# Selective scan: B spread by fp32 products, y summed on TensorE and copied by ScalarE, preparation two states forward

## The chip, the cores and the metric

The kernel runs on one core of one Trainium2 chip. It is one program of several layers on an activation of 8192 positions by 128 channels. The time is the device time of one execution in microseconds (us), lower is better. Engines are named TensorE (PE in the rows; PEld is its weight load), VectorE (DVE), ScalarE (ACT), GpSimd (POOL) and SyncE (SP).

## What is computed

The change lies in the first layer, a two-dimensional selective scan. Cut to what matters here:

```python
x_hwwh = jnp.stack([x_flat, x_t], axis=1)                        # rows first, columns first
xs = jnp.concatenate([x_hwwh, jnp.flip(x_hwwh, axis=-1)], axis=1)  # and both backwards: K = 4
x_dbl = jnp.einsum('bkdl,kcd->bkcl', xs, x_proj_w)
dts, Bs, Cs = jnp.split(x_dbl, [DT_RANK, DT_RANK + D_STATE], axis=2)
dts = jnp.einsum('bkrl,kdr->bkdl', dts, dt_w)
...
delta = jax.nn.softplus(dts + dt_bias[None, :, :, None])
def step(h, inp):                     # over the 4096 positions
    d_t, x_t, B_t, C_t = inp
    dA = jnp.exp(d_t[..., None] * As)
    h = dA * h + (d_t * x_t)[..., None] * B_t[:, :, None, :]
    y = jnp.einsum('bkdn,bkn->bkd', h, C_t)
    return (h, y)
...
return ys + Ds[None, :, :, None] * xs  # the four directions are then added
```

There are 2 images, 4 directions k, 256 channels (2 halves of 128 partitions), 16 states n and 4096 positions, which are cut into 8 chunks of 512.

## The kernel before

`scan_layer` runs, for each of the 2 images, a convolution, `selective_scan` and a gated output. `selective_scan` works through 4 x 8 = 32 chunks, one after the other; `t` is the chunk's number, `s` its parity. Every engine has its own instruction list, written by the same skeleton `pieces`: `work(k, c, t, s, before, after)` goes through the 16 states of chunk `t`, and in the step of state `n` it also issues `prepare(n, ...)`, the piece of the preparation of chunk `t + 1` that is due there. The lists run in order on their engines; semaphores join them. The numbers in `prepare` (`if n == 4`) are thus the order written by hand.

The work on one state:

- ScalarE makes `da = exp(delta * a)` for each half (line 476) into one PSUM bank a half, and saves the last column of h (`save`, line 467).
- The product u * B (`dbx`) is made by VectorE for ten states (`DVE_N`, line 552) and by GpSimd for six (`POOL_N`, line 607). VectorE's B rows are spread over the partitions by TensorE into `ps_b` (line 386), GpSimd's by DMA.
- VectorE runs the recurrence, one scan instruction a half (line 580), into one of 4 buffers `h`.
- GpSimd multiplies h by C in place (line 619). It waits for the saved column.
- TensorE adds h into `ps_y` with an identity matrix (`add_y`, line 394), 3 states (`LAG`) behind in its list. The scan of state n + 4 waits for this sum, since it takes the same buffer `h`.

At the end of a chunk `ps_y` holds its y. VectorE adds it to `y` in SBUF (`y_add`, line 542) in the step of state 3 of the next chunk; TensorE's sum of state 0 waits for that.

The preparation: TensorE projects xc (`n == 0`, line 366) into `ps_p`; ScalarE copies the B and C rows out, which SyncE stores to HBM and loads back spread (`n == 1`). B for TensorE's spread is split into three bf16 parts stacked on 96 partitions, high, middle and low (lines 432, 436, 437 on ScalarE; the two subtractions 513 and 516 on VectorE). The step sizes follow: a product with `dtw` (`n == 4`, line 372), Abs and Relu (5, 6), Exp (7), Ln and Square (8) on ScalarE, four VectorE instructions (9, 10, 11; lines 523 to 535), and u = delta * xc on GpSimd (`n == 12`, line 596), which VectorE awaits before the first product of the next chunk.

Directions 0 and 2 read and write `xc` and `y` along rows, 1 and 3 along columns, through a view (`piece`) whose inner stride is 64 elements. `y` begins as xc times the sum of D, set by VectorE (line 503) at the start of the scan. The selection table `sel` is loaded and cast once before both images (line 2424). In a later layer, line 898, ScalarE writes the tile `gate` through a view with a stride of 64 as well.

## Time and profile before

| what | value |
|---|---|
| median of 3 runs | 9373.44 us (9364.98 to 9375.13) |
| profiled execution's own time | 9385.6 us |
| its span | 9383.7 us |
| mean granted TensorE clock | 0.889 of 2.4 GHz |
| busy over the span, PE / DVE / ACT / POOL | 76% / 70% / 51% / 37% |
| the two scans | about 204 to 2134 and 2385 to 4318 us of the span |

The shares are means over layers with different limits. GpSimd works in the scans only, so that its share there is far above 37%. The scans are read by their own stretches and by the order of instructions within a chunk. In the timeline, instructions in a row on one engine follow each other some 0.05 to 0.1 us closer than their durations say; where a step's cost is meant, the difference of two starts is the better number.

### The profile page before, as it was taken

What the parts mean: (1) busy time and instruction counts of PE and PEld (TensorE: products, weight loads), DVE (VectorE), ACT (ScalarE), POOL (GpSimd) and SP (SyncE); (2) the same over time, 40 slices, a digit from 0 to 9 for tenths busy, and PEclk for the clock granted to TensorE, in tenths of its full rate; (3) what the DMA queues carried; (4) which work ended last, traced back from release to release, by engine and by line L of the source; (5) the groups of instructions that cost most, each with busy time, mean ns of one, the idle gap of its engine ahead of it and who ended that gap; (6) DMA issues with size and microseconds to landing.
All of it is one profiled execution on the core that took longest, in us unless ns stands there. A gap on an engine that the chain in (4) does not pass through costs nothing. (4 is left out here: it accounts for less than half of the span.)

```text
span 9383.7 us, 94330 instructions
## 1 busy us (share of the span) xinstructions
PE 7142.2 (76%) x26048; PEld 3447.2 (37%) x26048; DVE 6545.9 (70%) x8104; ACT 4810.4 (51%) x5831; POOL 3461.4 (37%) x1486
## 2 busy tenths in 40 slices
PE   6777777778777777776649999999766777777767
PEld 2222222223222222222326777777422233323333
DVE  2999999993799999996662222222577777777756
ACT  1555555552455555553331222222488989999941
POOL 0998899891698899983000000000000000000000
PEclk9888888889888888888879999999799988898878
DMA  1322222220222223220011111110100000000000
GB/s 43 100 100 98 94 100 100 97 94 0 88 101 98 94 99 101 95 97 29 0 51 53 46 46 49 46 50 31 41 1 1 1 1 1 1 1 1 1 2 17
DMA packets 171617, 484.29 MB, mean 52 GB/s; under 512 B 18728, under 2 KB 27176, under 8 KB 169392
## 3 DMA queue, kind: packets, MB, share of 16 engines
q1 hardware_dynamic: 171312, 480.90, 15.3%
q8 instruction: 109, 1.79, 0.1%
q14 instruction: 196, 1.61, 0.1%
HBM read 461.95 MB, written 18.87 MB: 51 GB/s over the span
## 5 line engine op out<-in xcount | busy, mean ns | idle before, releaser
L394 PE MATMUL ps_y_b<-h_b,common_sb 128*128 128x512 f32 x4096 | 2357.3, 712 | 950.7 <-POOL h_b L619 603.5
L619 POOL TENSOR_TENSOR h_b<-h_b,c_all_b 128x1024 f32<-128x1024 f32 x1024 | 2405.8, 2358 | 362.3 <-ACT state_b L467 350.1
L580 DVE TENSOR_TENSOR_SCAN h_b<-ps_da_b,state_b,dbx_b 128x512 f32<-128x512 f32 x2048 | 2495.8, 1265 | 37.0 <-ACT ps_da_b L476 19.5
L476 ACT ACTIVATE ps_da_b<-delta_b,neg_a_b 128x512 f32<-128x512 f32 x2048 | 1412.3, 690 | 1647.2 <-DVE h_b L580 1635.1
L394 PEld LDWEIGHTS ps_y_b<-h_b,common_sb 128*128 128x128 f32 x4096 | 855.2, 220 | 2235.0 <-issue 1085.6
L1971 DVE TENSOR_SCALAR u_tok<-g_rep,f_bias 128x1024 f32<-128x1024 f32 (+11 forms) x1760 | 1035.0, 654 | 451.4 <-PE ps_s L1941 447.7
L1899 ACT ACTIVATE u_tok<-u_tok 128x4096 f32<-128x4096 f32 (+7 forms) x440 | 1312.0, 3014 | 53.7 <-DVE u_tok L1971 53.2
L1677 DVE COPY u_tok<-s_ps_v 128x512 f32<-128x512 f32 x512 | 338.1, 691 | 1185.8 <-PE s_ps_v L1599 1185.3
L1941 PE MATMUL ps_s<-u_tok,w 128*32 128x512 f32 (+3 forms) x6336 | 781.4, 616 | 302.9 <-ACT u_tok L1899 301.2
L1647 ACT ACTIVATE u_tok<-s_ps_v 128x512 f32<-128x512 f32 x512 | 306.7, 599 | 1250.5 <-PE s_ps_v L1599 1241.2
L607 POOL TENSOR_TENSOR dbx_b<-u_b,b_all_b 128x1024 f32<-128x1024 f32 x384 | 906.5, 2361 | 0.2
L552 DVE TENSOR_TENSOR dbx_b<-u_b,ps_b_b 128x1024 f32<-128x1024 f32 x640 | 770.2, 1204 | 100.0 <-POOL u_b L596 94.8
L1610 PE MATMUL s_ps_o<-u_tok,phi_w 128*128 128x512 f32 x1536 | 690.3, 592 | 0.0
L1899 ACT ACTIVATE th_own<-th_own 128x4096 f32<-128x4096 f32 (+5 forms) x200 | 602.4, 3012 | 4.3 <-DVE th_own L1971 4.3
L1971 DVE TENSOR_SCALAR th_own<-g_rep,f_bias 128x1024 f32<-128x1024 f32 (+10 forms) x800 | 472.5, 653 | 96.0 <-PE ps_s L1941 95.6
L1597 PE MATMUL s_ps_v<-m_hi,x_hi 128*128 128x512 f32 x1024 | 506.9, 495 | 4.7 <-DVE x_lo L1266 4.7
L1610 PEld LDWEIGHTS s_ps_o<-u_tok,phi_w 128*128 128x128 f32 x1536 | 442.0, 296 | 162.5
L1941 PE MATMUL ps_s<-th_own,w 128*32 128x512 f32 (+3 forms) x2880 | 370.4, 632 | 164.5 <-ACT th_own L1899 164.4
L1941 PEld LDWEIGHTS ps_s<-u_tok,w 128*32 128x32 f32 x6336 | 177.0, 114 | 736.4 <-ACT u_tok L1899 402.0
L1926 PE MATMUL aps_o<-xtok,et 128*128 128x129 f32 (+1 forms) x2112 | 298.3, 295 | 175.9 <-DVE et L1983 100.2
L1599 PE MATMUL s_ps_v<-m_hi,x_lo 128*128 128x512 f32 x1024 | 405.0, 395 | 0.0
L1598 PE MATMUL s_ps_v<-m_lo,x_hi 128*128 128x512 f32 x1024 | 403.6, 394 | 0.0
(331 smaller groups left out, 7408.4 us busy)
## 6 DMA issues: line engine op xcount, KB each, us to landing
c_all_b<-bc_rows SPq DMA_DIRECT2D x512, 512.0 KB, 3.7
b_all_b<-bc_rows SPq DMA_DIRECT2D x384, 256.0 KB, 3.4
phi_w<-phi_table SPq DMA_DIRECT2D x48, 1024.0 KB, 5.6
u_tok<-phi_table SPq DMA_DIRECT2D x16, 1024.0 KB, 5.7
spectrum<-u_tok SPq DMA_DIRECT2D x32, 256.0 KB, 3.8
spec_in<-spectrum SPq DMA_DIRECT2D x64, 128.0 KB, 2.8
xt<-in_x_cm_dram SPq DMA_DIRECT2D x4, 1024.0 KB, 8.1
bc_rows<-bc_rows_b SPq DMA_DIRECT2D x64, 64.0 KB, 3.2
```

Source lines behind the costliest of these rows:

```text
L394: pe.matmul(ps_y[:, half, :], cm("ident"), h[n % HR][:, half, :], start=(n == 0), stop=(n == NS - 1)).then_inc(y_summed, 1)
L476: act.activation(da[half][:, :], delta[s][:, half, :], ACT.Exp, scale=neg_a[:, k, half, n:n + 1]).then_inc(da_ready, 1)
L552: dve.tensor_tensor(dbx[n % NR][:, :, :], u[s][:, :, :], halves(ps_b[i % 2][:, :], 2), ALU.mult).then_inc(dbx_ready, 1)
L580: dve.tensor_tensor_scan(h[r][:, half, order], da[half][:, order], dbx[n % NR][:, half, order], state[:, k % 2, half, n:n + 1], ALU.mult, ...
L607: pool.tensor_tensor(dbx[n % NR][:, :, :], u[s][:, :, :], halves(b_all[j // NB][:, j % NB, :], 2), ALU.mult).then_inc(pool_dbx_ready, 1)
L619: pool.tensor_tensor(h[n % HR][:, :, :], h[n % HR][:, :, :], halves(c_all[n // NQ % NR][:, n % NQ, :], 2), ALU.mult).then_inc(hc_ready, 2)
L1597: pe.matmul(ps_v[j][:, :], hi_x, hi_m, start=True, stop=False)
L1599: pe.matmul(ps_v[j][:, :], lo_x, hi_m, start=False, stop=True).then_inc(mixed, 1)
L1610: mm = pe.matmul(ps_o[s][:, :], phi_w[sign][s][:, :, 4 * kg + k], v[n % 2][:, k, :, :].rearrange("p s e -> p (s e)"), start=(n == 0 and k ...
L1899: act.activation(some, some, ACT.Tanh).then_inc(tanh_ready, 1)
L1941: mm = pe.matmul(ps_s[k % 2][32 * j:32 * (j + 1), h:h + c], w2[:, g, :], th[(k * QG + g) % TH][:, j, h:h + c], start=(g == 0), stop=(g == ...
L1971: ins = dve.tensor_scalar(th[i % TH][:, j, 0:m * P], g_flat[:, bass.ds(key0 * P, m * P)], f_flat[:, bass.ds(tile * QB + (QG * j + g), 1)], ...
```

## The change

1. The split of B is gone: both subtractions, ScalarE's casts, the table `sel` with its load and cast. `spread_b` multiplies the 16 fp32 rows of B by column n of the identity matrix, read with a step of 0, which spreads row n over 128 partitions. It waits for `rows_ready`, and ScalarE's copy into `rows` waits for products of the chunk before the last.
2. The old y is added on TensorE: in `add_y` of state 8 a product of the identity and the chunk's piece of `y` goes into `ps_y` first. `y_add` on VectorE becomes `put_y` on ScalarE, a copy of `ps_y` to `y`, in the step of state 2 of the next chunk.
3. The preparation from the step-size product on stands two states earlier: 4 to 2, 5 and 6 to 3 and 4, 7 to 5, 8 to 6, 9 to 11 to 7 to 9, and u from 12 to 10.
4. TensorE waits at the start of `selective_scan` until `y` is set.

```diff
             def _(pe):
-                pe.sem_inc(rest_ready, LAST)
...
-                    if n == 4:
+                    if n == 2:
                         pe.wait_ge(dts_ready, t + (1 + LAST))
-                        pe.wait_ge(rest_ready, t + (1 + LAST))
...
                     if n == 0:
-                        pe.wait_ge(split_mid_ready, t + 1)
-                        pe.wait_ge(split_low_ready, t + 1)
+                        pe.wait_ge(rows_ready, t + 1)
...
-                        pe.matmul(ps_b[i % 2][:, :], sel[:, n, :], split[s][:, :], start=True, stop=True).then_inc(b_ready, 1)
+                        pick = cm("ident")[0:NS, n:n + 1]
+                        pe.matmul(ps_b[i % 2][:, :], bass.AP(tensor=pick.tensor, offset=pick.offset,
+                                                             ap=[list(pick.ap[0]), [0, P]]), rows[s][0:NS, :],
+                                  start=True, stop=True).then_inc(b_ready, 1)
...
+                        if n == NS // 2:
+                            pe.matmul(ps_y[:, half, :], cm("ident"), piece(y, k, c, half), start=False, stop=False)
                         pe.matmul(ps_y[:, half, :], cm("ident"), h[n % HR][:, half, :],
...
+                pe.wait_ge(y_started, 2)
                 pieces(pe, prepare, work)
...
             def _(act):
...
+                            act.wait_ge(dbx_ready, t * ND + (FREE - ND))
                         act.activation(rows[s][:, :], ps_p[0:32, 0, :], ACT.Copy).then_inc(rows_ready, 1)
-                        act.activation(split[s][:, :], ps_p[0:96, 0, :], ACT.Copy).then_inc(hi_ready, 1)
...
-                    if n == 3:
-                        act.wait_ge(rest_ready, t + (1 + LAST))
-                        act.activation(split[s][32:64, :], rest[32:64, :], ACT.Copy).then_inc(split_mid_ready, 1)
-                        act.activation(split[s][64:96, :], rest[64:96, :], ACT.Copy).then_inc(mid_ready, 1)
...
-                    if n in (5, 6):
-                        half = n - 5
+                    if n in (3, 4):
+                        half = n - 3
...
+                def put_y(k, c, t):
+                    act.wait_ge(y_summed, t * H2 + (H2 + 2 * HR))
+                    act.activation(piece(y, k, c), grid(ps_y[:, :, :]), ACT.Copy).then_inc(y_added, 1)
...
+                        if n == 2 and before:
+                            put_y(*before)
...
             def _(dve):
...
-                    if n == 2:
-
-                        dve.wait_ge(hi_ready, t + 1)
-                        dve.tensor_tensor(rest[0:96, :], ps_p[0:96, 0, :], split[s][:, :], ALU.subtract).then_inc(rest_ready, 1)
-                    if n == 4:
-                        dve.wait_ge(mid_ready, t + 1)
-                        dve.tensor_tensor(split[s][64:96, :], rest[64:96, :], split[s][64:96, :],
-                                          ALU.subtract).then_inc(split_low_ready, 1)
...
-                def y_add(k, c, t):
-                    part = piece(y, k, c)
-                    dve.wait_ge(y_summed, t * H2 + (H2 + 2 * HR))
-                    dve.wait_ge(y_added, t + 1)
-                    dve.tensor_tensor(part, part, grid(ps_y[:, :, :]), ALU.add).then_inc(y_added, 1)
...
                 def prepare(n, k, c, t, s):
-                    if n == 12:
+                    if n == 10:
                         pool.wait_ge(delta_ready, t + (1 + LAST))
```

ScalarE's list at the start of a chunk (the loop's second chunk of a pair), from the copies of the projection to the exponentials of state 3; `ps_da_b_0` and `_1` are the two halves' da, `state_b<-h_b_1` the saved column of state 1. Before:

```order
L431 ACTIVATE bc_rows_b_0<-ps_p_b 32x512
L432 ACTIVATE bc_split_b_0<-ps_p_b 96x512
L433 ACTIVATE bc_rest_b<-ps_p_b 8x512
L475 REGISTER_ALU
L476 ACTIVATE ps_da_b_0<-delta_b_1,neg_a_b 128x512
L475 REGISTER_ALU
L476 ACTIVATE ps_da_b_1<-delta_b_1,neg_a_b 128x512
L467 ACTIVATE state_b<-h_b_1 128x2
L475 REGISTER_ALU
L476 ACTIVATE ps_da_b_0<-delta_b_1,neg_a_b 128x512
```

and now:

```order
L429 ACTIVATE bc_rows_b_0<-ps_p_b 32x512
L430 ACTIVATE bc_rest_b<-ps_p_b 8x512
L472 REGISTER_ALU
L473 ACTIVATE ps_da_b_0<-delta_b_1,neg_a_b 128x512
L472 REGISTER_ALU
L473 ACTIVATE ps_da_b_1<-delta_b_1,neg_a_b 128x512
L460 ACTIVATE state_b<-h_b_1 128x2
L464 REGISTER_ALU
L465 ISA
L465 ACTIVATE y_b<-ps_y_b 128x2x512
L472 REGISTER_ALU
L473 ACTIVATE ps_da_b_0<-delta_b_1,neg_a_b 128x512
```

The copy of y stands between the saved column of state 1 and da of state 3, and one cast is gone. TensorE's list in the same place, from the sum of the last state of the chunk before (`h_b_3`) on. Before:

```order
L386 MATMUL ps_b_b_1<-bc_split_b_1,sel_sb 128x512
L390 REGISTER_ALU
L394 MATMUL ps_y_b<-h_b_3,common_sb 128x512
L390 REGISTER_ALU
L394 MATMUL ps_y_b<-h_b_3,common_sb 128x512
L390 ISA
L394 MATMUL ps_y_b<-h_b_0,common_sb 128x512
L390 REGISTER_ALU
L394 MATMUL ps_y_b<-h_b_0,common_sb 128x512
```

and now:

```order
L378 MATMUL ps_b_b_1<-bc_rows_b_1,common_sb 128x512
L384 REGISTER_ALU
L390 MATMUL ps_y_b<-h_b_3,common_sb 128x512
L384 REGISTER_ALU
L390 MATMUL ps_y_b<-h_b_3,common_sb 128x512
L363 REGISTER_ALU
L364 MATMUL ps_p_b<-bc_rest_b,dtw_sb 128x512
L366 MATMUL ps_p_b<-bc_rest_b,dtw_sb 128x512
L384 ISA
L390 MATMUL ps_y_b<-h_b_0,common_sb 128x512
L384 REGISTER_ALU
L390 MATMUL ps_y_b<-h_b_0,common_sb 128x512
```

The step-size product (`dtw_sb`) now stands right behind the chunk's last sum and ahead of the first sum of the new chunk; before it came two states later.

## Rows read from the trace of the kernel before

**Rows 1.** Busy time of the engines in the first scan stretch (us, count), granted clock, DMA.

```profile
204.00:2134.00 1930.00, 1393.64 (x2624) 509.12 (x2624) 1841.86 (x1573) 1026.92 (x1922) 1722.22 (x739) 0.85 0.29 97
```

**Rows 2.** The page's costliest groups: count, busy us, mean ns, idle before and what ended it.

```profile
L580 DVE TENSOR_TENSOR_SCAN h_b<-ps_da_b,state_b,dbx_b 128x512 f32<-128x512 f32 x2048 | 2495.8, 1265 | 37.0 <-ACT ps_da_b L476 19.5
L476 ACT ACTIVATE ps_da_b<-delta_b,neg_a_b 128x512 f32<-128x512 f32 x2048 | 1412.3, 690 | 1647.2 <-DVE h_b L580 1635.1
```

**Rows 3.** Timeline, VectorE: adds of y (start us, us; idle before in brackets).

```profile
296.90 1.21 DVE L542 TENSOR_TENSOR y_b<-y_b,ps_y_b 128x1024 f32 x1
588.50 1.21 DVE L542 TENSOR_TENSOR y_b<-y_b,ps_y_b 128x1024 f32 x1
888.00 2.35 DVE L542 TENSOR_TENSOR y_b<-y_b,ps_y_b 128x1024 f32 x1
2083.30 2.36 DVE L542 TENSOR_TENSOR y_b<-y_b,ps_y_b 128x1024 f32<-128x1024 f32 x1
```

**Rows 4.** Timeline, VectorE, one even chunk.

```profile
515.66 1.22 DVE L552 TENSOR_TENSOR dbx_b<-u_b,ps_b_b 128x1024 f32<-128x1024 f32 x1 [1.17 <-POOL u_b L596]
516.80 2.45 DVE L580 TENSOR_TENSOR_SCAN h_b<-ps_da_b,state_b,dbx_b 128x512 f32<-128x512 f32 x2
519.17 1.20 DVE L552 TENSOR_TENSOR dbx_b<-u_b,ps_b_b 128x1024 f32<-128x1024 f32 x1
520.28 2.45 DVE L580 TENSOR_TENSOR_SCAN h_b<-ps_da_b,state_b,dbx_b 128x512 f32<-128x512 f32 x2
...
528.48 0.66 DVE L513 TENSOR_TENSOR bc_rest_b<-ps_p_b,bc_split_b 96x512 f32<-96x512 f32 x1
529.06 1.21 DVE L552 TENSOR_TENSOR dbx_b<-u_b,ps_b_b 128x1024 f32<-128x1024 f32 x1
530.19 1.21 DVE L542 TENSOR_TENSOR y_b<-y_b,ps_y_b 128x1024 f32 x1
...
535.39 1.28 DVE L580 TENSOR_TENSOR_SCAN h_b<-ps_da_b,state_b,dbx_b 128x512 f32<-128x512 f32 x1 [0.32 <-PE ps_y_b L394]
536.70 1.06 DVE L516 TENSOR_TENSOR bc_split_b<-bc_rest_b,bc_split_b 32x512 bf16<-32x512 f32 x1
```

**Rows 5.** Timeline, GpSimd, an even chunk, and u in an odd one.

```profile
515.40 4.66 POOL L619 TENSOR_TENSOR h_b<-h_b,c_all_b 128x1024 f32<-128x1024 f32 x2
520.25 2.35 POOL L619 TENSOR_TENSOR h_b<-h_b,c_all_b 128x1024 f32<-128x1024 f32 x1 [0.19 <-ACT state_b L467]
...
808.10 2.86 POOL L596 TENSOR_TENSOR u_b<-delta_b,xc_b 128x1024 f32<-128x1024 f32 x1
```

**Rows 6.** Timeline, the second subtraction in the first preparation.

```profile
212.60 0.68 DVE L516 TENSOR_TENSOR bc_split_b<-bc_rest_b,bc_split_b 32x512 bf16<-32x512 f32 x1 [1.34 <-ACT bc_split_b L437]
```

**Rows 7.** Timeline, TensorE, even and odd chunk; then busy times as in rows 1.

```profile
519.61 1.88 PE L366 MATMUL ps_p_b<-xc_b,xproj_sb 128*104 x4
...
531.55 3.75 PE L394 MATMUL ps_y_b<-h_b,common_sb 128*128 128x512 f32 x4 [6.40 <-DVE y_b L542]
...
816.58 3.60 PE L366 MATMUL ps_p_b<-xc_b,xproj_sb 128*104 x4
...
531.50:535.50 4.00, 3.95 (x5) 1.65 (x6) 3.66 (x4) 1.99 (x4) 3.41 (x3) 0.50 0.22 87
...
816.60:820.00 3.40, 3.40 (x5) 0.74 (x4) 3.40 (x4) 1.51 (x3) 3.40 (x2) 1.00 0.24 76
```

**Rows 8.** Groups by form, ScalarE: a dense 1024 wide copy, a strided 512 wide one.

```profile
L459 ACT ACTIVATE delta_b<-ps_p_b 128x1024 f32<-128x1024 f32 x64 | 64.2, 1004 | 0.1
L898 ACT ACTIVATE gate<-psg,b 128x512 f32 x16 | 18.2, 1139 | 32.6 <-PE psp L878 32.6
```

**Rows 9.** Timeline, the table's cast ahead of the scans; the first scan's start.

```profile
44.20 1.22 DVE L2424 CAST sel_sb<-wide_sel 96x2048 bf16<-96x2048 f32 x1 [8.57 <-PEq L71]
...
204.40 2.85 PE L366 MATMUL ps_p_b<-xc_b,xproj_sb 128*104 128x512 f32 x4 [3.04 <-ACTq L424]
205.71 4.62 DVE L503 TENSOR_SCALAR y_b<-xc_b,d_sum_b 128x4096 f32<-128x4096 f32 x2
```

More of the change, by code:

```diff
@@ L258, in selective_scan @@
         sq_bias = p.sb(f"sq_bias_b{b}", [P, 1])
-        split = [p.sb(f"bc_split_b{b}_{s}", [96, CH], BF16) for s in range(2)]
         rest = p.sb(f"bc_rest_b{b}", [P, CH])
@@ L406, in work @@
                         if n >= LAG:
-                            add_y(n - LAG, t)
+                            add_y(n - LAG, k, c, t)
                         elif before:
-                            add_y(n - LAG + NS, before[2])
+                            add_y(n - LAG + NS, *before)
                         if after:
@@ L485, in work @@
                         save(NS - 1, k, t)
+                        put_y(k, c, t)
                 act.wait_ge(a_ready, 2)
@@ L568, in work @@
                             scale_b(0, after[2], 1 - s)
-                        if n == 3 and before:
-                            y_add(*before)
                         if n in DVE_N:
@@ L583, in work @@
                             prepare(n, *after, 1 - s)
-                    if not after:
-                        y_add(k, c, t)
                 pieces(dve, prepare, work)
@@ L2375, in layouts @@
             "m_minus": a["L2_ffn_M_phi_minus"].transpose(2, 0, 1, 3).reshape(P, -1)}
[L2377 to L2379 removed]
     cmn, cmn_at = constants()
     arrays = {"x_cm": x_cm, "common": cmn, "wa": wa, "wb": wb,
[L2382 to L2383 removed]
+              "xproj": np.ascontiguousarray(xproj.reshape(P, -1)), "dtw": np.ascontiguousarray(dtw)}
     arrays.update({n: np.ascontiguousarray(v) for n, v in more.items()})
```

48 lines of the change are left out of this document (14 added, 34 removed).

## The prediction

> **What bounds the kernel now.** I read the busy times of the two scan stretches first, then the costliest groups, then one chunk engine by engine. The two selective scans last 1930 and about as many us of the span, and in the first of them VectorE is busy 1842 of 1930 us, GpSimd 1722, TensorE 1394, ScalarE 1027 [rows 1]. So VectorE sets the pace there, with GpSimd close behind. The recurrence itself waits for almost nothing: 37 us of idle time before 2048 scan instructions [rows 2]. One chunk is one period: the add of y starts at 296.90 for the first chunk and at 2083.30 thirty chunks later [rows 3], 59.55 us apiece. Chunks whose direction runs along rows (k = 0 and 2, "even") take 588.50 - 530.19 = 58.3 us [rows 3, 4]; so the others (k = 1 and 3, "odd", which read and write xc and y with a stride of 64) take 2 x 59.55 - 58.3 = 60.8.
>
> In the even chunk [rows 4] starts follow each other closer than durations say: a pair of scans takes 2.37 us (516.80 to 519.17), in longer runs 2.36; a product with B takes 1.11 to 1.14 (519.17 to 520.28, 529.06 to 530.19), I use 1.12. Two idle times are to be seen: 1.17 us before the chunk's first product, for u from GpSimd, and 0.32 us for TensorE behind the add of y. GpSimd spends 2.31 us on each instruction (two in 4.66) [rows 5].
>
> **What is removed.** Per chunk VectorE loses the first subtraction (528.48 to 529.06, 0.58 us), the second one (1.06 plus the usual gap, 1.10) and the add of y (as long as the product ahead of it, 1.21, so 1.13 from start to start) [rows 4]. That is 2.81 us of an even chunk. In an odd chunk the add lasts 2.35 and not 1.21 [rows 3], so it is 3.95 there. These lie on the bounding engine. The mean is 3.4 us.
>
> One of these prices could be read otherwise. The second subtraction takes 0.68 us where GpSimd stands still, in the first preparation, and 1.06 in the loop [rows 4, 6]. The Trainium skill (SBUF — State Buffer, "Who interferes with whom") says that a VectorE instruction with two SBUF inputs contends with a GpSimd one that reads SBUF; by that rule 0.38 us is waiting and the instruction itself is worth 0.68, and with that smaller price the sum below would be 62 x 0.4 = 25 us less. The waiting goes with the instruction, so I keep 1.10.
>
> **What is added and moved.** On TensorE a spread of B, one bf16 pass, becomes an fp32 product, which is two passes in the records, ten times a chunk. Four fp32 passes take 1.88 us at full clock [rows 7], the last one's end included, so they follow each other every 0.43 to 0.47 us; I use 0.43, 0.86 for a spread. A contraction over 16 rows is not in the trace, the nearest are the projection's 128; nothing speaks for less than the old pass or more than this. The y product adds two matmuls, 1.72 us, or 3.44 when y is read with a stride: the projection of xc, four passes too, takes 1.88 us in an even chunk and 3.60 in an odd one, the latter with a granted clock of 1.00 [rows 7]. With 64 passes for the sums, 20 for the spreads, 4 each for y, projection and step sizes it is 96 passes, 41 us of 54, hidden behind GpSimd, for which TensorE waits. What lies in a chain is counted below.
>
> On ScalarE two casts and the bf16 copy go, the copy of y comes. Dense it costs 1.00 us (128x1024, the Ln) [rows 8]. With a strided target the nearest row is the gate write, 1.14 us for 512 elements against 0.69 for a dense exponential [rows 2, 8]: 1.0 + 2 x 0.45 = 1.9 us. The bounds are 1.0, no penalty, and 2.3, VectorE's strided add. This instruction **adds a wait**: it stands between the exponentials of states 2 and 3, so da of state 3, and with it the recurrence, is queued behind TensorE's sum of the last state of the chunk before, which is behind GpSimd's last product.
>
> The preparation steps from the step-size product on come two states earlier on four engines; the instructions are the same, and u is made on GpSimd behind state 10 and not 12, with two of its state products fewer ahead. The copy of the rows stays at state 1, so SyncE's stores and loads, which hang on it, stay where they are; the wait that it gains, for products of two chunks before, is long met. The wait of 1.17 us for u should go, as should the 0.32.
>
> **The two engines together.** After the change an even chunk holds on VectorE 16 pairs of 2.36, 10 products and 4 preparation steps of 1.12: 53.4 us; on GpSimd 16 + 6 + 1 instructions of 2.31: 53.1 us (53.6 odd, where u takes 2.86 [rows 5]). They bound almost alike, so I laid the sixteen states side by side, time from VectorE's start of the chunk. GpSimd may multiply a state 1.08 us after its scan ends (519.17 to 520.25 [rows 4, 5]). The latest scan relative to GpSimd's own work is state 9: it ends at 33.7, when GpSimd has 30.0 us of its chunk behind it, so GpSimd must run at least 4.7 us behind or it idles. The earliest need is state 4, which reuses the buffer of state 0: it starts at 12.8, needs GpSimd's first 4.6 us and 1.15 us of TensorE, so GpSimd may be at most 7.0 us behind. There is room between 4.7 and 7.0: neither engine has to wait for the other.
>
> **The new chain.** From the end of GpSimd's state 13 TensorE does in order: sum 13 (1.72), the projection (1.72 even, 3.44 odd), sum 14 (1.72), a spread (0.86), sum 15 (1.72): 7.7 or 9.5 us. Then ScalarE's copy (1.0 or 1.9), and 1.0 for da of state 3 with the hand-overs. From scan 3 to the end of scan 9 VectorE needs 23.2 us, 1.1 more until GpSimd takes state 9, and GpSimd eight instructions to the end of state 13: 18.5 us, 19.0 odd. Round the loop: even 52.5, under VectorE's 53.4; odd 55.7, **above both engines**. So I expect 53.4 plus some tenths, 53.8, in even chunks, and 55.7 plus a half for stretches at half clock, 56.2, in odd ones; 55.0 on average. Before, TensorE ran at the lower level (1.2 GHz, granted 0.50) after the 6.40 us in which it waited for the add of y, and four passes took 3.75 us there [rows 7]; most of that idle time goes, as ScalarE's copy ends about when GpSimd's state 0 does.
>
> **The sum.** 59.55 - 55.0 = 4.55 us, for the 31 chunks of each scan that prepare a next one: 62 x 4.55 = 282 us. At each scan's start TensorE now waits for the two instructions that set y = d*xc, which end at 210.33, and no longer starts the projection at 204.40 [rows 9]: at most 5.9 us later, or none if the split that leaves this stretch took as long; I take 3 each. The cast of the selection table (1.22 us [rows 9]) and its load and barrier go, some 2 to 5 us. Against it stands ScalarE's shorter copy in each scan's tail. These come to about +1. Net -281 us: from the profiled execution's 9385.6 to 9105, and from the median of 9373.4, which lies 12 lower, to **9092**.
>
> **Rivals.**
> *Both engines full (17%).* The strided copy is cheap and the clock stays at 2.4 GHz, so the loop of odd chunks is no longer the limit: 53.5 and 53.7, mean 53.6, 5.95 x 62 = 369 us, **9005**. For it: the room of 2.3 us; against it: the projection's 3.60 us, a measured part of the loop.
> *Only the work goes (25%).* The waits of 1.17 and 0.32 come back as waits for ScalarE, or GpSimd idles as now because VectorE makes states in bursts: 3.4 x 62 = 210 us, **9164**. For it: GpSimd idles 208 of 1930 us now [rows 1], though it has less to do; against it: u comes two states sooner.
> *TensorE at half clock, slower (5%).* One mechanism: TensorE between GpSimd's states 10 and 15 has gaps of about 2 us, the granted clock falls to 0.50 there, and sums 13 to 15 with the spread take twice as long while ScalarE stands in its new wait and the recurrence behind it. Even 52.5 + 7.7 = 60.2, odd (the strided projection at its 3.44 either way) 55.7 + 6.0 = 61.7: mean 61.0, +1.4 x 62 = +88 us, **9460**. It decides from where three quarters of that stretch run at the lower level (4.55 of the 6.0 us between 55.0 and 61.0). For it: the clock does fall now, in stretches in which TensorE waits for GpSimd; against it: the projection, in just this place, ran at 1.00 [rows 7], and TensorE gets more to do there.
> *It eats itself up (3%).* Three quarters of that, or a copy and clock that add up to it: mean 59.5, no change, **9370**. Between this and the second rival lie another 5%.
>
> **How the numbers follow.** The forecast has 45%, from 9050 to 9130. The range reaches down to both engines full, 9005, and up past the work alone to 9195, which is a mean chunk of 56.7, odd ones near 58 with a copy of 2.3 us and half of the sums at half clock; about a tenth is left out at the top and less below. A change of under 0.2%, 19 us, can't be told from none. Faster: 45 + 17 + 25 + 5 = 92%; same 3%; slower 5%.
>
> **What would show it.** Right: the add of y and both subtractions are gone from VectorE's groups, the period falls to about 54 in even and 56 in odd chunks, the wait for u vanishes, and in odd chunks VectorE idles about 2 us before state 3 for da, with ScalarE's copy of some 1.9 us ahead of it. GpSimd's busy share of the scan rises to 97%. Wrong: a copy of 1.0 in odd chunks, or no wait before state 3 (then towards 9005); a granted clock of 0.50 at the chunk's start with sums of 3.4 us (towards 9460); waits for b_ready, the spread, before the products, which nothing above gives time for.

## The result and the profile after

The changed kernel takes **9231.74 us** (median of 4 runs, 9226.93 to 9242.47) against 9374.28 of the kernel before beside it: a ratio of **0.985, interval 0.9833 to 0.9867**. It is faster, but by 142 us and not by the 281 that were forecast, and it lies outside the range, 37 us above its upper end. The profiled execution took 9228.88, its span 9227.1.

The page's groups of the scan, with columns as in [rows 2]:

```profile
L562 DVE TENSOR_TENSOR_SCAN h_b<-ps_da_b,state_b,dbx_b 128x512 f32<-128x512 f32 x2048 | 2496.1, 1265 | 193.4 <-ACT ps_da_b L473 142.9
L598 POOL TENSOR_TENSOR h_b<-h_b,c_all_b 128x1024 f32<-128x1024 f32 x1024 | 2398.0, 2358 | 236.5 <-ACT state_b L460 231.3
...
L536 DVE TENSOR_TENSOR dbx_b<-u_b,ps_b_b 128x1024 f32<-128x1024 f32 x640 | 765.9, 1197 | 23.5 <-PE ps_b_b L378 11.3
```

In both scans together the recurrence waited 37.0 us before [rows 2] and waits 193.4 now, 142.9 of them for da from ScalarE. VectorE lost the work that it was to lose, and much of that came back as idle time. Its products wait 23.5 us, 11.3 of them for the spread.

The first scan in one row, columns as in [rows 1]:

```profile
204.00:2060.00 1856.00, 1664.86 (x3072) 551.52 (x3072) 1724.58 (x1473) 1000.80 (x1856) 1716.12 (x739) 0.92 0.30 101
```

It lasts 1856 us instead of 1930 [rows 1]. VectorE is busy 1725 of them, GpSimd 1716 (92%; 97% was forecast), and TensorE 1665 (90%), up from 1394 of 1930. Three engines are now busy for about 90% of the scan, TensorE partly at half clock.

ScalarE's copies of y, which mark the chunks as the adds did in [rows 3]; the bracket is ScalarE's wait for TensorE's last sum:

```profile
293.31 1.02 ACT L465 ACTIVATE y_b<-ps_y_b 128x1024 f32 x1 [1.99 <-PE ps_y_b L390]
...
800.70 1.95 ACT L465 ACTIVATE y_b<-ps_y_b 128x1024 f32 x1 [2.02 <-PE ps_y_b L390]
857.80 1.96 ACT L465 ACTIVATE y_b<-ps_y_b 128x1024 f32 x1 [1.98 <-PE ps_y_b L390]
915.60 1.96 ACT L465 ACTIVATE y_b<-ps_y_b 128x1024 f32 x1 [2.01 <-PE ps_y_b L390]
978.40 1.94 ACT L465 ACTIVATE y_b<-ps_y_b 128x1024 f32 x1 [1.98 <-PE ps_y_b L390]
...
2009.00 1.94 ACT L465 ACTIVATE y_b<-ps_y_b 128x1024 f32<-128x1024 f32 x1 [1.54 <-PE ps_y_b L390]
```

From 293.31 to 2009.00 are 30 chunks of 57.19 us, against 59.55 before and 55.0 forecast. The odd chunks are not alike: 57.1, 57.8, 62.8 us here. The miss is not theirs alone: over both scans odd chunks take 58.5 us on average (56.2 forecast) and even ones 56.0 (53.8 forecast), so about half of it lies in each kind.

The waits in the first scan, us in total, times, the longest:

```profile
DVE h_b L562 <- ACT ps_da_b L473: 78.5, 47, 4.2
...
DVE dbx_b L536 <- POOL u_b L575: 2.5, 1, 2.5
...
ACT bc_rows_b L429 <- PE ps_p_b L359: 87.7, 25, 8.9
```

VectorE's wait for u is gone but for the first chunk's. ScalarE waits 87.7 us to copy the projection's rows (line 429), which the working had not counted. Before, these two waits of the first scan were

```profile
DVE dbx_b L552 <- POOL u_b L596: 47.3, 32, 2.5
...
ACT bc_rows_b L431 <- PE ps_p_b L366: 13.9, 11, 2.3
```

### The profile page after: what moved, and what is told of

It reads as the page before. It is cut to its first block and busy times, and to the rows that moved or that the text cites. A ratio compares the mean times of both kernels' runs of the same rounds, so it can differ in the third digit from the quotient of the medians.

```text
span 9227.1 us, 95717 instructions
## 1 busy us (share of the span) xinstructions
PE 7680.6 (83%) x26944; PEld 3526.0 (38%) x26944; DVE 6317.0 (68%) x7911; ACT 4758.6 (52%) x5703; POOL 3447.3 (37%) x1486
## 5 line engine op out<-in xcount | busy, mean ns | idle before, releaser
L562 DVE TENSOR_TENSOR_SCAN h_b<-ps_da_b,state_b,dbx_b 128x512 f32<-128x512 f32 x2048 | 2496.1, 1265 | 193.4 <-ACT ps_da_b L473 142.9
L390 PE MATMUL ps_y_b<-h_b,common_sb 128*128 128x512 f32 x4096 | 2201.9, 666 | 268.9 <-POOL h_b L598 255.2
L390 PEld LDWEIGHTS ps_y_b<-h_b,common_sb 128*128 128x128 f32 x4096 | 766.4, 203 | 1665.5 <-issue 980.6
L378 PE MATMUL ps_b_b<-bc_rows_b,common_sb 16*128 16x512 f32 x1280 | 775.9, 688 | 26.4 <-DVE dbx_b L536 26.4
L536 DVE TENSOR_TENSOR dbx_b<-u_b,ps_b_b 128x1024 f32<-128x1024 f32 x640 | 765.9, 1197 | 23.5 <-PE ps_b_b L378 11.3
L378 PEld LDWEIGHTS ps_b_b<-bc_rows_b,common_sb 16*128 16x128 f32 x1280 | 202.2, 196 | 590.7 <-issue 485.8
```

The source lines that it names most:

```text
L378: pe.matmul(ps_b[i % 2][:, :], bass.AP(tensor=pick.tensor, offset=pick.offset, ap=[list(pick.ap[0]), [0, P]]), rows[s][0:NS, :], start=Tru ...
L390: pe.matmul(ps_y[:, half, :], cm("ident"), h[n % HR][:, half, :], start=(n == 0), stop=(n == NS - 1)).then_inc(y_summed, 1)
L536: dve.tensor_tensor(dbx[n % NR][:, :, :], u[s][:, :, :], halves(ps_b[i % 2][:, :], 2), ALU.mult).then_inc(dbx_ready, 1)
L562: dve.tensor_tensor_scan(h[r][:, half, order], da[half][:, order], dbx[n % NR][:, half, order], state[:, k % 2, half, n:n + 1], ALU.mult, ...
```

## Where the time is lost: two odd chunks

TensorE in the chunk from 800.70 to 857.80, from the sum of state 11 on:

```profile
839.98 3.55 PE L390 MATMUL ps_y_b<-h_b,common_sb 128*128 128x512 f32 x4 [2.09 <-POOL h_b L598]
843.47 1.20 PE L378 MATMUL ps_b_b<-bc_rows_b,common_sb 16*128 16x512 f32 x2
844.61 1.98 PE L390 MATMUL ps_y_b<-h_b,common_sb 128*128 128x512 f32 x4
...
847.57 1.98 PE L390 MATMUL ps_y_b<-h_b,common_sb 128*128 128x512 f32 x4
849.39 3.60 PE L359 MATMUL ps_p_b<-xc_b,xproj_sb 128*104 x4
852.81 1.90 PE L390 MATMUL ps_y_b<-h_b,common_sb 128*128 128x512 f32 x4
854.63 1.12 PE L378 MATMUL ps_b_b<-bc_rows_b,common_sb 16*128 16x512 f32 x2
855.68 1.98 PE L390 MATMUL ps_y_b<-h_b,common_sb 128*128 128x512 f32 x4
857.60 1.12 PE L364 MATMUL ps_p_b<-bc_rest_b,dtw_sb 8*128 8x512 f32 x2
```

Sum 11 waited 2.09 us for GpSimd, and four passes took 3.55 us there instead of 1.9. From then on TensorE stops for nothing until the step-size product at 857.60. The other engines in the same chunk:

```profile
803.26 4.92 DVE L562 TENSOR_TENSOR_SCAN h_b<-ps_da_b,state_b,dbx_b 128x512 f32<-128x512 f32 x4 [1.73 <-ACT ps_da_b L473]
...
855.09 2.46 DVE L562 TENSOR_TENSOR_SCAN h_b<-ps_da_b,state_b,dbx_b 128x512 f32<-128x512 f32 x2 [1.57 <-ACT ps_da_b L473]
...
860.37 3.74 DVE L562 TENSOR_TENSOR_SCAN h_b<-ps_da_b,state_b,dbx_b 128x512 f32<-128x512 f32 x3 [1.70 <-ACT ps_da_b L473]
...
827.80 2.37 POOL L598 TENSOR_TENSOR h_b<-h_b,c_all_b 128x1024 f32<-128x1024 f32 x1 [1.14 <-ACT state_b L460]
...
842.18 9.31 POOL L598 TENSOR_TENSOR h_b<-h_b,c_all_b 128x1024 f32<-128x1024 f32 x4
...
853.20 0.59 ACT L429 ACTIVATE bc_rows_b<-ps_p_b 32x512 f32<-32x512 f32 x1 [2.30 <-PE ps_p_b L359]
```

VectorE waits twice, not once: 1.57 us ahead of state 2 (at 855.09), whose da is queued on ScalarE behind the copy of the projection's rows (853.20, after a wait of 2.30), and 1.70 us ahead of state 3 (860.37), behind the copy of y.

Now the chunk from 915.60 to 978.40. TensorE first, then its granted clock in three stretches (columns as in [rows 1]), then VectorE and GpSimd:

```profile
955.64 3.16 PE L390 MATMUL ps_y_b<-h_b,common_sb 128*128 128x512 f32 x4 [2.09 <-POOL h_b L598]
...
960.72 3.78 PE L390 MATMUL ps_y_b<-h_b,common_sb 128*128 128x512 f32 x4
964.43 2.07 PE L378 MATMUL ps_b_b<-bc_rows_b,common_sb 16*128 16x512 f32 x2
966.44 3.72 PE L390 MATMUL ps_y_b<-h_b,common_sb 128*128 128x512 f32 x4
969.99 3.59 PE L359 MATMUL ps_p_b<-xc_b,xproj_sb 128*104 x4
...
955.00:960.00 5.00, 4.36 (x6) 1.33 (x6) 5.00 (x6) 3.02 (x6) 5.00 (x3) 0.63 0.46 147
960.00:965.00 5.00, 5.00 (x6) 1.67 (x6) 4.92 (x5) 1.96 (x4) 5.00 (x4) 0.50 0.61 204
...
970.00:980.00 10.00, 10.00 (x19) 2.95 (x17) 4.86 (x4) 4.17 (x6) 5.18 (x3) 1.00 0.01 3
...
918.17 4.92 DVE L562 TENSOR_TENSOR_SCAN h_b<-ps_da_b,state_b,dbx_b 128x512 f32<-128x512 f32 x4 [1.74 <-ACT ps_da_b L473]
...
975.69 2.46 DVE L562 TENSOR_TENSOR_SCAN h_b<-ps_da_b,state_b,dbx_b 128x512 f32<-128x512 f32 x2 [4.16 <-ACT ps_da_b L473]
980.95 4.92 DVE L562 TENSOR_TENSOR_SCAN h_b<-ps_da_b,state_b,dbx_b 128x512 f32<-128x512 f32 x4 [1.68 <-ACT ps_da_b L473]
...
957.83 9.29 POOL L598 TENSOR_TENSOR h_b<-h_b,c_all_b 128x1024 f32<-128x1024 f32 x4
```

The wait ahead of sum 11 (at 955.64) is the same 2.09 us, but the clock then stays at 0.50 (1.2 GHz) up to the projection: sums of 3.7 us, spreads of 2.07.

Both chunks, cut at the steps of the prediction's loop (start of scan 3 to the next start of scan 3; GpSimd's state 13 ends halfway through its group of four):

| step | forecast | 800 chunk | 915 chunk |
|---|---|---|---|
| scans 3 to 9 and hand-over to GpSimd | 24.3 | 24.54 | 25.28 |
| GpSimd's eight instructions | 19.0 | 19.03 | 19.03 |
| until TensorE begins sum 13 | 0 | 0.74 | 3.96 |
| sum 13 to sum 15 on TensorE | 9.5 | 10.03 | 11.76 |
| copy, da of state 3, hand-overs | 2.9 | 2.77 | 2.75 |
| loop | 55.7 | 57.11 | 62.78 |

VectorE's, GpSimd's and ScalarE's rows came out within 0.3 us, or within 1.0 in the disturbed chunk. TensorE's two rows did not.

Sum 13 begins late not in these two chunks alone. Before, TensorE stood waiting when GpSimd ended state 13, as in this row of sum 13 in an odd chunk:

```profile
813.32 3.43 PE L394 MATMUL ps_y_b<-h_b,common_sb 128*128 128x512 f32 x4 [0.23 <-POOL h_b L619]
```

In each scan's first 30 chunks, 60 in all, sum 13 began 0.05 us after GpSimd's state 13 every time before. Now it begins 0.69 to 3.95 us after it, 1.7 on average in even chunks as in odd ones, and over 2 us after it in 28 of the 60. The period follows: of the second to sixth chunks of the even directions, those that are under 1 us late take 54.1 us on average, those some 2.4 us late 55.7, those 3.8 and 3.95 us late 59.1.

That gave the theory to be tested: **TensorE is late**. It does not stand ready when GpSimd ends state 13, and its late row (projection, spread and sums) reaches VectorE twice through ScalarE's queue. In the expectations this is A, and F is its sharper form, that TensorE's own work fills the late part of an odd chunk. The rivals: the clock alone is lost and the loop's order does not matter; ScalarE's copy alone is the cause; VectorE's work still sets the pace.

## The experiments

All are edits of the changed kernel unless said otherwise. "Even" and "odd" are mean chunk periods in us by the starts of the copy of y (in e6 of the add), 30 of each kind, each scan's last one left out; "clock" is the granted clock of the first scan, up to 2020 or 2050 of the span (before: 2134).

| kernel | median us | ratio to before, interval | even | odd | clock |
|---|---|---|---|---|---|
| before | 9374 | 1 | 58.6 | 60.5 | 0.85 |
| changed | 9232 | 0.985 (0.9833 to 0.9867) | 56.0 | 58.5 | 0.92 |
| e1_copy_later | 9210 | 0.9822 (0.9805 to 0.9838) | 55.7 | 59.0 | 0.91 |
| e2_fill | 9152 | 0.9762 (0.9746 to 0.9778) | 54.9 | 57.3 | 0.96 |
| e3_proj_early | 9101 | 0.971 (0.9693 to 0.9726) | 54.7 | 55.9 | 0.93 |
| e4_prep_back | 9215 | 0.9829 (0.9813 to 0.9845) | 56.5 | 58.1 | 0.92 |
| e5_early_fill | 9094 | 0.9707 (0.9691 to 0.9723) | 54.2 | 56.2 | 0.96 |
| e6_add_on_vector | 9304 | 0.9931 (0.9914 to 0.9947) | 56.7 | 60.6 | 0.89 |
| e7_split_back | 9317 | 0.994 (0.9923 to 0.9957) | 58.5 | 58.5 | 0.87 |
| e8_early_copy3 | 9171 | 0.9788 (0.9772 to 0.9804) | 55.0 | 57.8 | 0.92 |
| e9_early_fill_y4 | 9070 | 0.9685 (0.9668 to 0.9702) | 53.9 | 55.1 | 0.97 |
| e10_one_pass | 9134 | 0.9744 (0.9728 to 0.976) | 54.5 | 57.1 | 0.90 |
| e11_rows_only | 9102 | 0.9709 (0.9693 to 0.9725) | 54.8 | 56.1 | 0.94 |
| e12_early_even_y4 | 9071 | 0.968 (0.9664 to 0.9696) | 53.9 | 55.2 | 0.94 |
| e13_y4_alone | 9216 | 0.9829 (0.9813 to 0.9846) | 55.7 | 58.4 | 0.92 |
| **e14_early_y4** | **9061** | **0.9663 (0.9647 to 0.9679)** | 53.7 | 55.4 | 0.93 |
| e15_early_y4_prep_back | 9265 | 0.9883 (0.9866 to 0.9899) | 55.6 | 60.0 | 0.92 |

### What TensorE's late row costs: e1, e2, e3

```diff
# e1_copy_later, ScalarE
-                        if n == 2 and before:
+                        if n == 3 and before:
                             put_y(*before)
# e2_fill, TensorE (zero: a 128x512 bf16 tile of zeros)
                 def add_y(n, k, c, t):
+                    if n in (10, 11, 12):
+                        for _ in range(6):
+                            pe.matmul(ps_y[:, 0, :], zero[:, 0:P], zero[:, :], start=False, stop=False)
# e3_proj_early, TensorE: prepare(0) no longer projects; later = the chunk after the next
+                        if n == 13 and later:
+                            project(*later)
```

> The changed kernel with ScalarE's copy of y one state later, behind da of state 3; TensorE's sum of state 0 still waits for it, so scan 4 does. A (the loop through TensorE's sums and the copy sets the odd chunks): the wait ahead of da of state 3 (1.70 us in the odd chunk at 800) goes, the loop loses 1.0 + 2.36 and gains a sum of 1.9, so odd chunks 57.1 -> about 55.8 and even ones stay at 54.05: 31 x 1.3 = 40 us, about 9190. B (only the clock matters, the wait lies in VectorE's slack): within 10 us of the changed kernel's 9232. C (the copy merely moves the wait to scan 4 in full): 9232 as well, but with VectorE's idle time ahead of scan 4 for the sum of state 0 as long as the old wait.

> The changed kernel with six one-pass bf16 products of zeros into the y sums ahead of TensorE's waits for states 10, 11 and 12, where GpSimd makes its last products of a chunk and u and TensorE stands for about 2 us each; they add nothing to y and some 1.3 us at full clock to a wait that is longer than that. A (the drop to a granted clock of 0.50 in just these waits costs the chunk about 1.9 us on average: even chunks mean 56.0 against 54.05 at their best, odd ones 58.9 against 57.1): the drops go, the scan's granted clock rises from 0.92 to 0.97 or more, 62 x 1.9 = 118 us less, about 9115. B (the loop at full clock alone; the drops are a consequence of waiting and cost nothing): 9232, or up to 9300 if the products of zeros stand in the way of the sums. D (the drops come from elsewhere, the fp32 spreads for one): clock and time unchanged, 9232.

> The changed kernel with TensorE's projection of the chunk after the next issued behind the sum of state 10, where TensorE waits for GpSimd, and no longer between the sums of states 13 and 14; ScalarE's copies of it stay at state 1. A (loop and clock): the loop from GpSimd's state 13 to da of state 3 loses 1.8 us even and 3.5 odd, the wait for the projection ahead of da of state 2 (1.57 us in the odd chunk at 800) goes, and the projection fills one of the waits in which the clock falls: odd 57.1 -> about 54.3, even 54.05 -> 53.8, and about half of the 1.9 us for the clock: 31 x 2.8 + 31 x 0.2 + 62 x 0.9 = 150 us, about 9080. A with the clock untouched: 9140. B (the projection's place does not matter, ScalarE's strided copy is what odd chunks wait for): no more than 10 us off 9232, with the wait ahead of da of state 3 still 1.7 us or more.

e1 gave 22 us of the 40, its interval overlaps that of the changed kernel, and the odd chunks, which A had falling by 1.3 us, went from 58.5 to 59.0. The copy's own wait is gone from ScalarE, but the wait for the projection stays, and VectorE still waits 76.3 us for da (78.5 in the changed kernel). ScalarE's waits in the first scan of e1:

```profile
ACT bc_rows_b L429 <- PE ps_p_b L359: 98.4, 26, 8.6
...
ACT y_b L465 <- PE ps_y_b L390: 0.2, 1, 0.2
```

One of the two waits was taken away and the other grew.

e2 kept the clock up and gave 80 us of the 118, about as much in an even chunk (1.1 us) as in an odd one (1.2). TensorE is over 2 us late at sum 13 in one of the 60 chunks there, and not in 28. e3, which issues the same projection out of the way, gave 131 us: 55.3 us a chunk, near the 55.0 that were forecast, though at a clock of only 0.93. In e3 VectorE's waits for da fall from 78.5 to 15.7 us in the first scan. So the place of the projection is the larger loss, and the clock's share of it was still open.

### Undoing one part: e4, e6, e7

```diff
# e4_prep_back: step-size product at 4, Abs and Relu 5 and 6, Exp 7, Ln 8, VectorE 9 to 11, u 12
# e6_add_on_vector: y_add on VectorE at n == 3, no put_y, no product of y
# e7_split_back: B split in bf16, spread_b with sel and split, as before;
#                the step-size product (at n == 2) waits for the first subtraction
+                        pe.wait_ge(rest_ready, t + (1 + LAST))
```

> The changed kernel with the preparation from the step-size product on back in its old places (two states later; u on GpSimd behind state 12). If the move took away the wait for u, 1.17 us a chunk, as the prediction had it: 62 x 1.1 = 70 us slower than the changed kernel, about 9300, with that wait back. If the change's loop through TensorE now ends later than u would: at most 20 us slower, about 9240, with u's wait hidden behind the wait for da. A side reading: with u behind state 12 GpSimd's gaps stand elsewhere, so the stretches at a granted clock of 0.50 should move by two states.

> The changed kernel with the y sum as before: VectorE adds ps_y to y in the step of state 3, no product of y on TensorE and no copy on ScalarE; spread and preparation stay changed. VectorE gets 1.13 us (even) and 2.30 (odd) back, TensorE loses 1.8 and 3.5. If VectorE's work still set the pace: 62 x 1.7 = 105 us slower than the changed kernel, about 9335. If the loop through TensorE sets it (A): the recurrence no longer waits for sum 15, the loop now goes by sum 15 and the add to sum 0 and scan 4; chunks 57 to 58, 9232 to 9290, with VectorE idle less and TensorE's long wait for the add of y back, and its clock lower.

> The changed kernel with B's bf16 split as before (both subtractions on VectorE, the casts on ScalarE, the table, one bf16 pass a spread); y sum and preparation stay changed, but the step-size product waits for the first subtraction. VectorE gets 1.68 us a chunk back, TensorE loses 10 x 0.6 = 6 us, of which one spread lies in the loop. If VectorE's work set the pace: 62 x 1.68 = 104 us slower than the changed kernel, about 9336. A (the loop through TensorE and its clock): the loop is 0.6 us shorter and the waits for GpSimd longer, so that the clock falls further; 9232 to 9270, with a lower granted clock in the scan than 0.92.

Against the changed kernel the y part is worth 72 us, the spread part 85 and the moved preparation -17, which its interval does not tell from nothing. They add up to 140 of the 142. The y part and the spread part are each worth more than the theory allowed (58 and 38 at most) and less than VectorE's whole price (105 and 104), so VectorE's work still counts for a part; but e7's edit adds a wait of its own (76.7 us on TensorE for the first subtraction in the first scan), so its number is an upper bound for the spread. In e4 the wait for u is back at its old size (47.3 us in the first scan before), and the time did not change by more than can be told:

```profile
DVE h_b L562 <- ACT ps_da_b L473: 46.4, 41, 2.4
DVE dbx_b L536 <- POOL u_b L575: 46.2, 32, 2.5
```

The 46.2 us for u stand in place of 32 us that VectorE no longer waits for da (78.5 - 46.4). The forecast's wait of 1.17 us was real, but another had taken its place.

### One loss or two: e5, e8, e9, e12, e14

```diff
# e5_early_fill: e3 with e2's zeros, at n in (10, 12)
# e8_early_copy3: e3 with e1's n == 3
# e9_early_fill_y4: e5 with the y product at state 4
-                        if n == NS // 2:
+                        if n == 4:
                             pe.matmul(ps_y[:, half, :], cm("ident"), piece(y, k, c, half), start=False, stop=False)
# e12_early_even_y4: e9, zeros only where k % 2 == 0
# e14_early_y4: e9 without zeros
```

> The projection two chunks ahead behind the sum of state 10, as in e3_proj_early (9101), and also the products of zeros ahead of the sums of states 10 and 12, as in e2_fill. A (loop and clock are two separate losses): what e3 kept of the second one goes too; its chunks fall from 55.06 on average to about 54.2, even 54.0 and odd 54.5: 62 x 0.85 = 53 us less, about 9050. B (with the projection out of the loop, the clock costs nothing more, since e3's stretches at half clock stand elsewhere, at the chunk's start): 9101 within 15 us. C (the products of zeros now stand in the way of the sums, TensorE being busy up to sum 13): slower than 9101, some 9130.

> e3_proj_early (9101) with ScalarE's copy of y one state later as in e1_copy_later. A: what e3 still waits for the last sum ahead of the copy (37 us a scan, of which da of state 3 feels a part) goes: 62 x 0.4 = 25 us less, about 9075. C (the wait moves to scan 4, which the copy's end plus one sum releases): 9101 within 10 us. If sum 0, coming later, lets the clock fall at the chunk's start (TensorE waits there for the copy): slower, up to 9140.

> e5_early_fill (9094; odd chunks at a granted clock of 1.00 last 55.8 us, with TensorE busy without a wait from the y product at state 8 to the step-size product, 925.7 to 957.2) with the y product moved from state 8 to state 4. F (in odd chunks TensorE's own work from state 8 on is now the limit: y product 3.5, projection 3.5, sums 1.9, spreads 1.05): the 3.5 us go into the waits ahead of sums 5, 7 and 8 (0.84 + 0.96 + 1.68) and odd chunks fall to about 54.5, even ones stay at 53.5 to 54: 31 x 1.3 = 40 us less than e5, about 9055. Rival (TensorE's row without a wait is only following GpSimd closely; the loop through the copy sets the period): 9094 within 10 us.

> A candidate for the better kernel: projection two chunks ahead as in e3_proj_early, y product at state 4, and the products of zeros (states 10 and 12) in even chunks only, where e5 was faster than e3 (54.17 against 54.71), and none in odd ones, where e3 was (55.40 against 55.79). Even about 54.1, odd about 54.5 if the move of the y product works as F has it: 55.06 -> 54.3, 62 x 0.75 = 47 us less than e3, about 9055. If the y product's place doesn't matter: about 9075. If odd chunks without zeros fall to the lower clock in the wait that the move opens: 9100 or more.

> Projection two chunks ahead and y product at state 4, no products of zeros at all: against e9_early_fill_y4 (9070) and e12_early_even_y4 (9071) it leaves out the zeros alone. If the stretches at half clock still cost once TensorE's late work is out of the way: 9095 to 9110, the chunks longer where the clock falls. If they cost only what delays sum 15 (F): about 9075, even chunks 53.5 to 54.0, odd 54.5, at a lower granted clock than the 0.97 of e9.

e5 raised the clock of e3 from 0.93 to 0.96 and gained 7 us, nothing that can be told, as B had it. One stretch of an odd chunk of e5, columns as in [rows 1], from the y product to the end of the step-size product:

```profile
925.74:957.20 31.46, 31.46 (x66) 10.41 (x66) 30.25 (x26) 15.80 (x30) 30.48 (x13) 1.00 0.34 117
```

At full clock TensorE is busy all 31.46 us, 2.6 of them with the zeros: its own work is the limit there in e5. e9 moves the y product into the waits ahead of it: the median odd chunk falls from 56.2 to 54.5, the even one stays at 53.5, and the time is 24 us lower, of 40 expected, which is at the edge of what the intervals can tell. e12, with zeros in even chunks alone, is level with e9 (9071), 16 us above its forecast.

e8 missed: 70 us slower than e3. The copy, now behind da of state 3, starts when VectorE lets it, and TensorE waits for it ahead of sum 0 (in e3 11.0 us in all):

```profile
PE ps_y_b L394 <- ACT y_b L472: 46.6, 21, 4.8
```

That is 36 us more in the first scan, as much as the 35 us a scan that e8 is slower.

e14 answers the question on the clock. It is e9 without the zeros, at 0.93 instead of 0.97, and no slower: 9061, within 0.1% of e9. In its odd chunk from 939.70 to 994.20 the clock falls at the start, a spread taking 2.07 us, and all that VectorE waits is this:

```profile
939.70:994.20 54.50, 52.52 (x97) 16.97 (x96) 53.88 (x47) 31.65 (x58) 53.69 (x24) 0.94 0.30 108
...
944.28 2.07 PE L382 MATMUL ps_b_b<-bc_rows_b,common_sb 16*128 16x512 f32 x2
...
948.55 1.28 DVE L569 TENSOR_TENSOR_SCAN h_b<-ps_da_b,state_b,dbx_b 128x512 f32<-128x512 f32 x1 [0.26 <-PE ps_y_b L394]
950.11 1.28 DVE L569 TENSOR_TENSOR_SCAN h_b<-ps_da_b,state_b,dbx_b 128x512 f32<-128x512 f32 x1 [0.28 <-PE ps_y_b L394]
```

VectorE is busy 53.88 of 54.50 us, GpSimd 53.69. So the two are one loss as far as these runs tell: once the projection and sum 15 are out of the way, the half clock that is left costs nothing visible. The zeros take TensorE 2.6 us a chunk themselves, so a small cost of the clock may be balanced by leaving them out. e14 beats both kernels, 3.4% under the one before and some 1.9% under the changed one.

### TensorE's load: e10, e11, e13

```diff
# e10_one_pass: rows16, ident16: bf16 copies of rows (ScalarE, n == 4) and of the identity
-                        ... rows[s][0:NS, :],
+                        ... rows16[s][0:NS, :],
# e11_rows_only: projection, y product and copy with rowwise(t_x, k, c) = piece(t_x, k // 2 * 2, c)
# e13_y4_alone: the y product at n == 4, as in e9, nothing else
```

> The changed kernel with B's rows rounded to bf16 (one more ScalarE copy of 32x512 at state 4) and the spread a single bf16 pass with a bf16 identity; the middle and low parts of B are left out. TensorE loses about 10 x 0.6 = 6 us a chunk, VectorE gets nothing back. F (TensorE's own work limits the odd chunks): odd chunks lose 1 to 2 us, even ones stay: 20 to 60 us less than the changed kernel, 9170 to 9210. Rival 1 (the fp32 spreads lie in waits for GpSimd anyway, as the prediction had it, all but the one ahead of sum 15): 9232 - 62 x 0.6 = 9195 at full clock, 9232 if the clock eats it. Rival 2 (clock): with less to do TensorE waits longer for GpSimd, the granted clock falls below 0.92 and the chunks get longer: 9232 to 9290. The clock of the scan tells rival 2, the kind of chunk that gains tells F from rival 1.

> The changed kernel with all three strided accesses of odd chunks made dense: the projection reads xc, the y product reads y, and the copy writes y along rows in every direction; the transposition of directions 1 and 3 is left out in these places (u still reads xc with a stride). TensorE loses 2 x 1.7 us an odd chunk, ScalarE 0.95. A and F alike (the loop through TensorE, or its work): odd chunks become like even ones, 58.9 -> about 56.3 with the same 1.9 for the clock: 31 x 2.6 = 80 us less than the changed kernel, about 9150. If only the clock kept odd chunks long: 9232 within 15 us.

> The changed kernel with nothing but the y product moved from state 8 to state 4 (projection in its place, no products of zeros). F (TensorE's work from state 8 to the copy is a cost of its own, the prediction's 'hidden behind GpSimd' being wrong for it): the y product (1.8 us even, 3.5 odd) leaves that stretch; chunks gain up to 1.5 us, 9150 to 9200. Clock: TensorE, with less to do there, waits longer for states 10 to 12 and the granted clock falls more often, which takes the gain back: 9225 to 9260, with the scan's clock under 0.92. Hidden, as predicted: 9232 within 10 us with the same clock.

e10 shows what the two-pass spreads cost: 98 us, more than any of its readings allowed, with VectorE's work unchanged and the clock lower (0.90). F had the even chunks staying; they gained as much as the odd ones (56.0 to 54.5, 58.5 to 57.1). In an odd chunk of it, from the sum of state 11 on, and GpSimd's states 12 to 15:

```profile
939.18 3.78 PE L393 MATMUL ps_y_b<-h_b,common_sb 128*128 128x512 f32 x4 [2.82 <-POOL h_b L605]
...
943.80 3.78 PE L393 MATMUL ps_y_b<-h_b,common_sb 128*128 128x512 f32 x4 [0.30 <-POOL h_b L605]
947.51 0.60 PE L381 MATMUL ps_b_b<-rows_b,ident_b 16*128 16x512 bf16 x1
948.04 2.33 PE L393 MATMUL ps_y_b<-h_b,common_sb 128*128 128x512 f32 x4
...
941.40 9.27 POOL L605 TENSOR_TENSOR h_b<-h_b,c_all_b 128x1024 f32<-128x1024 f32 x4
```

The clock falls just as in the changed kernel, but with spreads of 0.60 instead of 2.07 us TensorE waits for GpSimd again ahead of sum 12. It is still late at sum 13, by 2.00 us (state 13 ends halfway through GpSimd's group, at 946.04) and not by 3.96; in the 60 chunks of e10 it is never later than that, and 1.3 us late on average. Periods over 60 us, 7 of 30 odd ones in the changed kernel, don't occur.

e11, which leaves out the transposition in these three places, gave 129 us, 50 more than expected. It gained in even chunks too (56.0 to 54.8), and all of that in the ten even chunks next to a change of direction: the last two of an even direction carry the strided projection of the next one, and the first behind an odd direction begins with its strided copy. These ten fall from 58.2 to 54.5 us on average, the other twenty stay at 54.9. e13 gave 16 us of the 30 to 80 that F had, not told from nothing: with the projection still in the loop, no gain from the y product's place can be told.

### The moved preparation once more: e15

```diff
# e15_early_y4_prep_back: e14 with the preparation as in e4_prep_back
```

> e14_early_y4 with the preparation back in its old places (two states later, u behind state 12), which cost nothing in e4_prep_back because the wait for u lay beside others. If VectorE and GpSimd set the period once TensorE no longer does, the wait for u (1.17 us a chunk before the change) now costs in full: 62 x 1.0 = 60 us slower than e14, about 9135. If it still lies beside another wait: within 20 us of e14.

Undone in e14, the move is worth 204 us, far more than expected. In even chunks it is the forecast's term: their median goes from 53.5 to 54.85. In odd chunks it is more. Two waits that grew are candidates: the step-size product no longer fills TensorE's wait for the copy of y, and ScalarE then waits for that product; the first scan of e15 has

```profile
PE ps_y_b L394 <- ACT y_b L472: 99.4, 30, 5.1
...
ACT u_b L449 <- PE ps_p_b L368: 65.4, 23, 5.5
```

The two are not separated by a run. A part of this belongs to the experiment: its projection also has to wait for step sizes that come two states later.

## Why the prediction was wrong

**Right.** The sign, and that VectorE's removed work and the wait for u would go. The copy of y took 1.02 and 1.96 us (1.0 and 1.9 forecast). VectorE's wait ahead of state 3, with the copy ahead of it, is where it was put (1.70 us, about 2 forecast). GpSimd's part of the loop is 19.03 (19.0). An undisturbed even chunk takes 54.0 us (53.8), the odd loop 57.1 (55.7). Waits for the spread stayed small (11.3 us in both scans). The terms outside the periods were small: the first chunk's mark lies 3.6 us earlier, and the 62 periods, 59.17 us on average before and 56.96 now, each scan's last one among them, account for 137 of the 142 us.

**The step that failed** is TensorE's: "it is 96 passes, 41 us of 54, hidden behind GpSimd, for which TensorE waits", and with it the chain that begins at the end of GpSimd's state 13 as if TensorE stood ready there. Three things were wrong in it:

1. *TensorE starts sum 13 late.* In the table of the two chunks that is 0.74 and 3.96 us, and 1.7 on average over 60 chunks, where it was 0.05 in the kernel before. Some 0.7 us of it are there at full clock: GpSimd's states 12 and 13 end 2.33 us apart, and between them TensorE has sum 12 and a spread, 2.96 us (844.61 to 847.57); even the prediction's own prices make 2.58. In e2 the median delay is 0.71, in e10, with one-pass spreads, the smallest is 0.05. The rest comes from the stretch at half clock behind the wait of 2.09 us. The prediction had such a stretch as its slower rival, at 5%, and argued against it that TensorE gets more to do there. It gets more to do and still waits ahead of sum 11, because GpSimd makes u and its last products there; what is added then takes twice as long. Chunks of the rival's size, over 60 us, are 7 of the 30 odd ones; its mean of 61.0 was not reached.
2. *The second wait.* "The copy of the rows stays at state 1" was taken to mean that nothing changes. But da of state 2 is queued behind it on ScalarE, and the projection that it waits for comes later. 13.9 us of waiting are found there in the first scan before and 87.7 after.
3. *The passes were priced too low.* From start to start a sum takes 1.82 or, ahead of a product over fewer rows, 1.92 us (855.68 to 857.60) and not 1.72, a spread 1.05 and not 0.86 (854.63 to 855.68). From sum 13 to 15 that is 0.53 us. An undisturbed even chunk of the changed kernel holds TensorE busy for 48 us of 54.0 with just the 96 passes, not for 41; a full odd chunk of e5, at full clock, for 52 of 55.8 (its zeros, twelve products of 0.22, are 2.6 of it), where the prediction's prices with both strided reads make 44.7.

**The strided work in even chunks** was not in the sum, which gave it to odd chunks alone. The ten even chunks that carry a strided projection or begin with a strided copy take 58.2 us, the other twenty 54.9: 33 of the 139 us that were missed, and e11 takes them away.

**The waits for u and the add**, 1.49 us a chunk and 92 us in all, were counted as gained because nothing was late next. The projection and sum 15 were; e4 shows it for u. Of the removed work, 3.4 us a chunk or 210 us, e6 and e7 together show 157 left, net of what was added for it, and e7's part is an upper bound. The rival "only the work goes" (9164) was thus still too low.

**The rival "both engines full"** (9005) turned out to describe what the hardware could do, only not with this change: e14's even chunks last 53.7 us, and its median odd one 54.8.

On the price of the clock the Trainium skill (TensorE: Matmul & The Clock Gate, "HAM oscillation — how this bites in real kernels") counts, in its example, half of the time at the lower level as lost. By that rule, as an estimate, the changed kernel's clock of 0.92 (the lower level for 16% of some 1850 us a scan) would cost about 295 us in both scans, and raising it to 0.96 would give half of that back. The runs differ: e2 gained 80 us from just this rise, e14 is as fast at 0.93 as e9 at 0.97, and e10 gained 98 us while the clock fell. The clock is lost TensorE time; whether it is lost time depends on who waits.

Not settled: how much of the time the second wait costs by itself, which of its two waits makes e15's odd chunks long, and whether the second subtraction was worth 1.10 or 0.68 us (no run takes one of these alone).

## What to carry to other kernels

Work that is moved from the bounding engine to a "free" one must be laid out on the receiving engine from its last wait to its next consumer; a busy share (41 of 54 us) does not say whether it is late at the one point that matters. Look for what is queued behind each copy on the engine between, here ScalarE: a transfer that stays in its place still moves when its producer does. And work on which this chunk's last result does not depend belongs into an engine's waits, not between that result and its reader: moving the projection and the y product there gave 170 us with the same instructions. Where work differs by direction, look also at the chunks at a change of direction: the work for the next one is done in them.

## What was not expected of the hardware

- The granted clock fell to 0.50 behind waits of 2.09 us in a chunk in which TensorE was busy 52.6 of 57.1 us, and after the same wait it came back within one sum (840) or only after five products at work without a pause (955.64 to 969.99).
- An fp32 product over 16 rows takes 1.05 us at full clock from start to start when it stands between products over 128 rows, against 0.32 us for the bf16 one (955.45 to 955.77 in e10).
- Six bf16 products of zeros with 512 columns take 1.31 us (944.48 to 945.79 in e5), 0.22 each, and three such groups a chunk raised the scan's granted clock from 0.92 to 0.96 (e2); an fp32 product of a sum takes 0.91 (half of 1.82). That is a factor of about four, as the Trainium skill has it for true fp32 (FP8 and Floating Point Precision, "TensorE Precision Notes"); the profile's records show it as two passes.
